# Sort logits from one folded weight table, and turned buckets in a bank shared with the turned sort weights

## The chip, the cores and the metric

One core of a Trainium2 chip runs the whole program. The metric is the device time of one execution in microseconds (us). Three executions of the kernel before took 1110.13, 1110.25 and 1112.09 us, a median of 1110.25. One further execution was recorded by the hardware profiler; all rows below are from it.

## The reference, cut to what matters

x has 16 batches of 256 tokens of 128 features. A layer normalises x, scales and shifts it per batch (h), runs sixteen attention heads of 64 features over it, adds the result, and then runs a mixture of eight experts. Four of the heads attend locally. The other twelve (SH) cut the tokens into 64 buckets of four and mix the buckets by a soft sort before they attend. The change concerns how the logits of that sort are computed:

```python
q = x @ w_q ; k, v = split(x @ w_kv)          # 16 heads of 64
bq, bk, bv = buckets of q, k, v of the last 12 heads   # 64 buckets of 4 tokens
feats = concatenate([bq.sum(2), bk.sum(2)], -1)        # 64 buckets x 128
R = softmax(relu(einsum('bud,bdv->buv', feats, sort_w)))
bk_r = einsum('buv,bvtd->butd', R, bk)                 # buckets mixed by R
bv_r = einsum('buv,bvtd->butd', R, bv)
```

The sum over a bucket and the projections are linear, so with hsum (h summed over each bucket, 64 x 128) the features are hsum @ [w_q, w_k] and the logits are hsum @ [w_q, w_k] @ sort_w. The kernel mixes the buckets of h itself by R (its "mix") and projects the mixed tokens to keys and values.

## The kernel before

Five engines run their own lists of instructions, written out by hand and tied by semaphores. The batches pass through *slots*, slot(-1) to slot(15), one after the other (lines 1596 to 1688 for TensorE); slots 1 to 12 are a loop on the chip. Slot b attends for batch b, prepares keys, values and queries of batch b+1, sorts batch b+2, and does the second norm of batch b-1. Slots -1 to 13 sort; slots 0 to 13 have attention, projection and sorting together; slot 14 attends and projects but has nothing left to sort. Batch 0 is sorted in a prologue. After the slots come the gate, a top-k search and the experts, which the change does not touch.

PSUM has eight banks. Banks 0 to 2 turn as the ring that ScalarE empties: each use ("xT", "mix0", "feat0", ...) takes the next bank, and the list in `a_uses` is their order; `open_a` has TensorE wait until the use three places earlier is emptied (semaphore act_evac). Banks 3 and 4 alternate for what VectorE empties: eight score tiles, the logits "R", four query tiles "Q0" to "Q3", "out"; `open_v` waits for the use two places earlier (vec_evac). Banks 5 and 6 hold turned probabilities.

TensorE's order in a slot is: the turn of the normalised tokens (L1368); four rounds w of two score tiles (L1508 for w = 0, L1511 for the others), the first three followed by a third of the mixing (mix, L1441); in round 2, between scores and mix, the features (L1388), 24 products for twelve heads, each issued twice as every f32 product here; then the turned buckets hb (L1376), which mixing needs one slot later; three own_keys (L1408), three sorted_keys (L1467), the logits R (L1399, twelve products), three more own_keys and queries(0) (L1408), sorted_keys, queries(1) and local keys (L1408), turned probabilities (L1530, L1532) among queries(2) and (3), probability times values (L1548), values (L1476, L1479), second norm (L1566, L1572, L1576), local values (L1451), r_turn, which turns the sort weights (L1429), and the output projection (L1557).

ScalarE copies each ring bank to SBUF in the same order (L1093 is the helper that most of these copies share; L1132 copies the turned sort weights RT), scales the turned tokens into hTt (L1101) and takes the exponentials. VectorE masks the scores (L666, L669), sums them (L673), does the softmax (L683 to L707), takes the logits out of their bank (L642), copies the queries (L713), and multiplies the output by its gate (L726), after which the next slot's scores may start. hsum is VectorE's L632.

The sort weights lie in SBUF as sortw, 128 features by twelve heads by 64; feats, the features, has the same size. In the prologue TensorE turns the condition (L1341), makes the modulation (L1345, L1348), turns batch 0 (L1368), and does features, hb, logits and r_turn for it once. hTt stays in place from one slot's turn to the next one's.

Of the kernel before, what the change touches and what calls it, by code (L numbers as in the profile page):

```python
# [14 lines left out]
P = 128  # L15
NB, NT, D = 16, 256, 128
H, LH, DH = 16, 4, 64
# [37 lines left out]
A_FIRST = ["xT", "feat0", "feat1", "hb", "RT0", "RT1"]  # L55


def a_uses(prep, sort):

    order = ["xT"] * sort  # L60
    order += [f"mix{k}" for k in range(4)] * prep
    order += ["feat0", "feat1"] * sort
    order += [f"mix{k}" for k in (4, 5)] * prep
    order += ["hb"] * sort
    order += ([f"K2{k}" for k in range(6)] + ["KL"] + [f"V2{k}" for k in range(6)] + ["VL0", "VL1"]) * prep
    order += ["RT0", "RT1"] * sort
    return {name: k for k, name in enumerate(order)}
# [18 lines left out]
def adaln_sinkhorn_moe(nc, x_d, wq_d, wkv_d, wout_d, bout_d, sortw_d, gatew_d, w1_d, b1_d, w2_d, b2_d,  # L86
                       ws1_d, bs1_d, ws2_d, bs2_d, c_d, wmod_d, out_d):
    ctx = ExitStack()
    with ctx:
        def sb(name, shape, dt=F32):  # L90
            return ctx.enter_context(nc.sbuf_tensor(name, shape, dt))
# [8 lines left out]
        sortw = sb("sortw", [P, SH, NU])  # L100
# [33 lines left out]
        hb = sb("hb", [P, TPB * D])  # L134
        feats = sb("feats", [P, SH * NU])
        Rx = sb("Rx", [P, SP_, NU])
# [5 lines left out]
        sorts = RT[:].rearrange("p h s t u -> p (h s t u)")[:, 0:SH * NU]  # L142
        mixed_kv = sb("mixed_kv", [P, 3, SH * NT])
        hm = mixed_kv[:, 0, :].rearrange("p (h n) -> p h n", h=SH)
        q_area = sb("q_area", [P, E * FC * D])
# [141 lines left out]
        ln1, ln2 = sem("ln1"), sem("ln2")  # L287

# [783 lines left out]
        def _(act):  # L1072
# [3 lines left out]
            act.dma_start(sortw[:, :, :], sortw_d.rearrange("o h f v -> f (o h) v")).then_inc(sortw_ld, 16)  # L1076
# [4 lines left out]
            a.copy(cT[:, :], bank[7][:, 0:NB]).then_inc(cT_ready, 1)  # L1081
            act.wait_ge(mod_full, 1)
# [28 lines left out]
            def features(use):  # L1111
                for name, out, width in (("feat0", feats[:, 0:512], 512), ("feat1", feats[:, 512:SH * NU], SH * NU - 512)):
                    u, bk = use(name)
                    evac(u, bk, out, bk[:, 0:width])

            def buckets_out(use):
                u, bk = use("hb")
                evac(u, bk, hb[:, :], bk[:, 0:TPB * D])

# [8 lines left out]
            def r_turned(use):  # L1128
                for i, (h0, h1) in enumerate(((0, 4), (4, SP_))):
                    u, bk = use(f"RT{i}")  # L1130
                    act.wait_ge(act_full, u + 1)
                    a.copy(sorts[:, h0 * P:h1 * P], bk[:, 0:(h1 - h0) * P]).then_inc(act_evac, 1)  # L1132

            def mixed(use, parts):
                out = hm.rearrange("p h (u t) -> p h t u", t=W)
                for k in parts:
# [64 lines left out]
            turn(0, *first("xT"))  # L1201
            in_order(0, 1)
            features(first)
            buckets_out(first)
# [6 lines left out]
            def slot(b):  # L1211
# [9 lines left out]
                if prep:  # L1221
                    mixed(use, range(4))
                if sort:
                    features(use)
                if prep:
                    mixed(use, (4, 5))
                if sort:
                    buckets_out(use)
# [107 lines left out]
        def _(pe):  # L1336
# [4 lines left out]
            t_.transpose(bank[7][:, 0:NB], c_act[:, :], ident[0:NB, 0:NB]).then_inc(cT_full, 1)  # L1341
            pe.wait_ge(cT_ready, 1)
# [28 lines left out]
            def buckets(use, turned):  # L1371

                pe.wait_ge(act_evac, turned)
                o = open_a(*use("hb"))
                for T in range(TPB):
                    last = t_.transpose(o[:, T * P:(T + 1) * P], hTt[:, 2 * T:2 * T + 2, :].rearrange("p t u -> p (t u)"),  # L1376
                                        ident[:, :])
                last.then_inc(act_full, 1)

            def features(n, use):  # L1380

                pe.wait_ge(hsum_ready, n + 1)
                for j in range(SH):
                    if j % 8 == 0:
                        o = open_a(*use(f"feat{j // 8}"))
                    h = LH + j
                    for s in range(2):
                        last = t_.matmul(o[s * DH:(s + 1) * DH, (j % 8) * NU:(j % 8 + 1) * NU],  # L1388
                                         lhsT=w_all[:, s * HD + h * DH:s * HD + (h + 1) * DH], rhs=hsum[:, :],
                                         start=True, stop=True)  # L1390
                    if j % 8 == 7 or j == SH - 1:
                        last.then_inc(act_full, 1)

            def sorting(featured, use, bk):

                pe.wait_ge(act_evac, featured)
                o = open_v(use, bk)
                for j in range(SH):
# [187 lines left out]
            pe.wait_ge(w_ld, 32)  # L1586
# [7 lines left out]
            r_turn(0, first)  # L1594

            def slot(b):
# [26 lines left out]
                if sort:  # L1623
                    buckets(use, a_base(b) + au["xT"] + 1)
# [10 lines left out]
                if sort:  # L1635
                    sorting(a_base(b) + au["feat1"] + 1, *vuse("R"))
# [45 lines left out]
                if sort:  # L1682
                    r_turn(m, use)
# [204 lines left out]
```

## Time and profile before

| | |
|---|---|
| median of three executions | 1110.25 us |
| the profiled execution | 1112.91 us |
| its span, first to last instruction | 1111.1 us |
| TensorE busy, of the span | 915.4 us, 82% |
| VectorE busy | 663.0 us, 60% |
| ScalarE busy | 581.2 us, 52% |
| GpSimd busy | 345.3 us, 31% |
| mean granted clock of TensorE | 0.962 |

The span ends some 1.8 us short of the execution's time. Busy shares are means over stages with different limits. A granted clock of 1.00 is TensorE's upper level, 2.4 GHz, and 0.50 its lower, 1.2 GHz. In a timeline a row is a group of equal instructions: start, time from the first to the last, engine, line, operation, tiles and shapes, count; in brackets how long the engine was idle before it, and what released it. Where a row shows two instructions that overlap, the durations of single rows add up to more than the stretch.

### The profile page before, as it was taken

To read this page: it belongs to the slowest core of one execution; us is meant where nothing else is said; L and a number is where in the kernel's file an instruction comes from. 1 tells how busy PE (TensorE), PEld (TensorE's weight loads), DVE (VectorE), ACT (ScalarE), POOL (GpSimd) and SP (SyncE) were. 2 spreads that over 40 slices of the span, in tenths; PEclk is the share of its full clock that TensorE was granted. 3 is DMA by queue.
4 is the path that set the end of the run, shared out by engine and by line. 5 is a ranking of instruction groups with operands and counts; after the bars stand their busy time and mean duration, and the time that the engine had idled before them with its cause. 6 is when DMAs were issued, how large, how long until landed. Compare 5 with 4: busy or idle time off the path is not lost.

```text
span 1111.1 us, 32913 instructions
## 1 busy us (share of the span) xinstructions
PE 915.4 (82%) x11827; PEld 779.2 (70%) x11828; DVE 663.0 (60%) x1902; ACT 581.2 (52%) x1286; POOL 345.3 (31%) x303
## 2 busy tenths in 40 slices
PE   3789999999999999999999999568886777777750
PEld 2568878778778778788788788457775666666650
DVE  6663864955955856856747647647796433333325
ACT  2466666666666566566666666144442444444430
POOL 5011202202202202202202112102223888888871
PEclk9899999999999999999999999789998999999995
DMA  6600000000000000000000002040000333333337
GB/s 192 226 2 2 2 6 5 0 5 5 0 5 5 0 5 0 5 5 0 5 5 0 6 6 87 6 121 1 1 1 16 41 44 42 43 41 44 41 40 229
DMA packets 52989, 35.78 MB, mean 32 GB/s; under 512 B 8836, under 2 KB 48832, under 8 KB 52816
## 3 DMA queue, kind: packets, MB, share of 16 engines
q1 hardware_dynamic: 38304, 23.89, 7.1%
q0 software_dynamic: 12800, 9.83, 6.8%
q10 hardware_dynamic: 1840, 1.44, 0.5%
q8 instruction: 31, 0.51, 0.2%
q14 instruction: 14, 0.11, 0.0%
HBM read 21.69 MB, written 13.46 MB: 32 GB/s over the span
## 4 chain that ended last, share of the span: by engine, by line
PE 48%; DVE 23%; DMA 12%; issue 10%; POOL 2%; ACT 2%; SPq 1%; DVEq 1%; POOLq 0%
PE bank L1479 6%; DMA ffn_sum<-Pe,scatter_at 6%; PE bank L1548 6%; PE bank L1557 5%; PE bank L1511 5%; PE bank L1532 4%; DMA Pe<-ffn_rows,gather_at 4%; PE bank L1441 3%; PE bank L1408 3%; PE bank L1451 3%; DVE Mt L669 2%; DVE Sc L673 2%; PE bank L1838 2%; PE bank L1827 2%; PE bank L1388 2%
## 5 line engine op out<-in xcount | busy, mean ns | idle before, releaser
L1093 ACT COPY mixed_kv<-bank 128x512 f32<-128x512 f32 x288 | 202.6, 769 | 113.1 <-PE bank L1467 49.2
L473 POOL TENSOR_TENSOR Pe<-smask,Sc 128x512 f32<-128x512 f32 x92 | 107.0, 1194 | 401.4 <-DVE Sc L700 401.4
L1408 PE MATMUL bank<-split 128*128 128x256 f32 x768 | 111.9, 292 | 26.8 <-ACT mixed_kv L1093 10.8
L1408 PEld LDWEIGHTS bank<-split 128*128 128x128 f32 x768 | 96.2, 189 | 42.9 <-DVE Rx L642 15.4
L541 POOL DMA_INDIRECT ffn_sum<-Pe,scatter_at x72 | 113.9, 1582 | 27.8 <-issue 20.9
L726 DVE TENSOR_TENSOR x<-bank,gates 128x256 f32<-128x256 f32 x16 | 6.8, 425 | 188.4 <-PE bank L1557 188.4
L1314 ACT ACTIVATE mixed_kv<-bank,biasT 128x128 f32<-128x128 f32 x288 | 82.3, 368 | 59.4 <-PE bank L1827 59.4
L673 DVE TENSOR_REDUCE Sc<-Mt 128x32 f32<-128x512 f32 x96 | 99.7, 1081 | 0.0
L1479 PE MATMUL bank<-w_all,mixed_kv 128*64 128x64 f32 x1536 | 92.3, 222 | 0.0
L1476 PE MATMUL bank<-w_all,hT 128*64 128x512 f32 (+1 forms) x256 | 90.1, 487 | 0.0
L1479 PEld LDWEIGHTS bank<-w_all,mixed_kv 128*64 128x64 f32 x1536 | 89.6, 138 | 0.0
L1838 PE MATMUL bank<-q_area,mixed_kv 128*128 x576 | 83.0, 288 | 0.5 <-ACT mixed_kv L1314 0.5
L1827 PE MATMUL bank<-mixed_kv 128*128 128x128 f32 x576 | 82.2, 287 | 0.0
L531 POOL DMA_INDIRECT Pe<-ffn_rows,gather_at x72 | 70.8, 984 | 33.4 <-DVE gather_at L999 20.9
L1838 PEld LDWEIGHTS bank<-q_area,mixed_kv 128*128 128x128 f32 x576 | 70.6, 193 | 9.4 <-issue 4.7
L994 DVE TENSOR_SCALAR mixed_kv<-w 128x512 f32 x72 | 31.0, 431 | 76.7 <-issue 65.0
L1827 PEld LDWEIGHTS bank<-mixed_kv 128*128 128x128 f32 x576 | 71.4, 195 | 2.2
L478 POOL COPY h2T<-h2c 128x256 f32 (+1 forms) x16 | 6.3, 396 | 208.9 <-ACT h2c L1185 208.9
L1820 PE MATMUL bank<-ident,Pe 128*128 128x128 f32 x72 | 23.8, 330 | 57.6 <-DMA Pe<-ffn_rows,gather_at 57.6
L669 DVE TENSOR_TENSOR Mt<-bank,smask 128x512 f32<-128x512 f32 x96 | 61.8, 687 | 14.9 <-PE bank L1511 14.3
L1511 PEld LDWEIGHTS bank<-mixed_kv,q_area 64*64 64x64 f32 x1536 | 43.6, 136 | 36.8 <-issue 36.8
L1441 PE MATMUL bank<-RT,hb 64*128 64x512 f32 (+1 forms) x256 | 56.2, 536 | 7.2 <-ACT feats L1093 3.5
(241 smaller groups left out, 1884.2 us busy)
## 6 DMA issues: line engine op xcount, KB each, us to landing
ffn_sum<-Pe SPq DMA_DIRECT2D x2, 2112.0 KB, 18.0
gates<-gate_rows SPq DMA_DIRECT2D x1, 2048.0 KB, 10.6
ffn_rows<-h_row SPq DMA_DIRECT2D x16, 128.0 KB, 1.9
w<-in_L_ffn_W_dram SPq DMA_DIRECT2D x1, 2048.0 KB, 8.0
h2T<-ffn_sum SPq DMA_DIRECT2D x4, 512.0 KB, 5.9
w<-ffn_sum SPq DMA_DIRECT2D x4, 512.0 KB, 6.0
out_dram<-x SPq DMA_DIRECT2D x4, 512.0 KB, 3.2
x<-in_L_attn_x_dram SPq DMA_DIRECT2D x2, 768.0 KB, 9.3
```

Source lines behind the costliest of these rows:

```text
L473: nc.gpsimd.tensor_tensor(*spread_of(j), ALU.mult).then_inc(p_ready, 1)
L541: nc.gpsimd.indirect_dma_start(sums_d[k % 2], bass.IndirectOffsetOnAxis(ap=scatter_at[:, k:k + 1], axis=0), y[k], None, compute_op=ALU.add ...
L669: v.tensor_tensor(Mt[:, s, :], bk[:, :], smask[:, :], ALU.mult).then_inc(vec_evac, 1)
L673: v.tensor_reduce(Sc[:, 2 * (w - 1) + s, :, :].rearrange("p g (s j) -> p (g s) j", j=W), Mt[:, s, :].rearrange("p (x u j) -> p x j u", x=2 ...
L1093: a.copy(out, in_).then_inc(act_evac, 1)
L1408: last = t_.matmul(out, lhsT=w_[:, col:col + P], rhs=of_tokens(h_), start=(k == 0), stop=(k == len(parts) - 1))
L1441: last = t_.matmul(o[s][:, at], lhsT=hb[rows, T * P:(T + 1) * P], rhs=sorts[rows, cols], start=True, stop=True)
L1476: last = t_.matmul(o[own:own + GQ, at:at + (h1 - h0) * DH], lhsT=hT[:, W + GQ * g:W + GQ * (g + 1)], rhs=w_all[:, col + h0 * DH:col + h1 * ...
L1479: last = t_.matmul(o[srt:srt + GQ, at + (j - h0) * DH:at + (j - h0 + 1) * DH], lhsT=hm[:, j, GQ * g:GQ * (g + 1)], rhs=w_all[:, col + j * ...
L1511: last[s] = t_.matmul(o[s][c * GQ:(c + 1) * GQ, at * KEYS:(at + 1) * KEYS], lhsT=q, rhs=K2[rows, u - LP, g * KEYS:(g + 1) * KEYS], start=T ...
L1827: last = t_.matmul(bank[k % 2][:, c * P:(c + 1) * P], lhsT=w1_now[k % 3][:, c * P:(c + 1) * P], rhs=rows_T[k % 2], start=True, stop=True)
L1838: last = t_.matmul(bank[2 + k % 2][:, 0:D], lhsT=hid[k % 2][:, c, :], rhs=w2[:, bass.ds(e, 1), c, :].rearrange("p o d -> p (o d)"), start= ...
```

## The change

A table *folded* is made once in the prologue: for each sorted head its query and key weights (128 x 64 each) times the matching half of its sort weights (64 x 64), summed, which gives 128 x 64 for each of twelve heads. The weights are turned on TensorE for that (twelve turns into banks 1, 2 and 4, three copies by ScalarE), and 24 products (K of 64 rows, the two row halves alternating between banks 4 and 7) fill the table. In a slot the logits are then hsum against that table, two products of 384 columns, one to each half of the output partitions. The features, their bank uses, copies and waits go. The turned buckets hb lose their own bank use: r_turn turns them at the end of the slot into the free half of the second RT bank, and ScalarE's one copy of 512 columns takes both; hb lies behind the sort weights in RT. The sort weights are loaded by four DMAs instead of one, into the buffer of feats.

```diff
-A_FIRST = ["xT", "feat0", "feat1", "hb", "RT0", "RT1"]
+A_FIRST = ["xT", "RT0", "RT1"]
     order = ["xT"] * sort
-    order += [f"mix{k}" for k in range(4)] * prep
-    order += ["feat0", "feat1"] * sort
-    order += [f"mix{k}" for k in (4, 5)] * prep
-    order += ["hb"] * sort
+    order += [f"mix{k}" for k in range(6)] * prep
...
-        sorts = RT[:].rearrange("p h s t u -> p (h s t u)")[:, 0:SH * NU]
+        turned_R = RT[:].rearrange("p h s t u -> p (h s t u)")
+        sorts, hb = turned_R[:, 0:SH * NU], turned_R[:, SH * NU:SH * NU + TPB * D]
+        w_turned = mixed_kv[:, 0, 0:SH * P]
...
-            act.dma_start(sortw[:, :, :], sortw_d.rearrange("o h f v -> f (o h) v")).then_inc(sortw_ld, 16)
+            for k in range(2):
+                for s in range(2):
+                    act.dma_start(sortw[s * DH:(s + 1) * DH, k, :, :],
+                                  sortw_d.rearrange("o (j s) f v -> s f (o j) v", s=2)[s, k * DH:(k + 1) * DH, :, :]
+                                  ).then_inc(sortw_ld, 16)
...
             a.copy(cT[:, :], bank[7][:, 0:NB]).then_inc(cT_ready, 1)
+            for i in range(3):
+                act.wait_ge(wqk_full, i + 1)
+                a.copy(w_turned[:, i * 4 * P:(i + 1) * 4 * P], bank[(1, 2, 4)[i]][:, :]).then_inc(wqk_set, 1)
             act.wait_ge(mod_full, 1)
...
             def r_turned(use):
-                for i, (h0, h1) in enumerate(((0, 4), (4, SP_))):
+                for i in range(2):
                     u, bk = use(f"RT{i}")
-                    act.wait_ge(act_full, u + 1)
-                    a.copy(sorts[:, h0 * P:h1 * P], bk[:, 0:(h1 - h0) * P]).then_inc(act_evac, 1)
+                    evac(u, bk, turned_R[:, i * 512:(i + 1) * 512], bk[:, :])
...
             turn(0, *first("xT"))
+            act.wait_ge(fold_full, 2)
+            for s in range(2):
+                last = a.copy(folded[:, s, :], bank[(4, 7)[s]][:, 0:SP_ * NU])
+            last.then_inc(fold_set, 1)
             in_order(0, 1)
-            features(first)
-            buckets_out(first)
             r_exponent(0)
...
             t_.transpose(bank[7][:, 0:NB], c_act[:, :], ident[0:NB, 0:NB]).then_inc(cT_full, 1)
+            pe.wait_ge(w_ld, 32)
+            for i in range(2 * SP_):
+                k, j = i // SP_, i % SP_
+                col = k * HD + (LH + 2 * j) * DH
+                last = t_.transpose(bank[(1, 2, 4)[i // 4]][:, (i % 4) * P:(i % 4 + 1) * P], w_all[:, col:col + P], ident[:, :])
+                if i % 4 == 3:
+                    last.then_inc(wqk_full, 1)
             pe.wait_ge(cT_ready, 1)
...
-            def sorting(featured, use, bk):
+            def sorting(n, use, bk):
+                pe.wait_ge(hsum_ready, n + 1)
-                pe.wait_ge(act_evac, featured)
                 o = open_v(use, bk)
-                for j in range(SH):
-                    last = t_.matmul(o[(j % 2) * NU:(j % 2 + 1) * NU, (j // 2) * NU:(j // 2 + 1) * NU],
-                                     lhsT=feats[:, j * NU:(j + 1) * NU], rhs=sortw[:, j, :], start=True, stop=True)
+                for s in range(2):
+                    last = t_.matmul(o[s * NU:(s + 1) * NU, 0:SP_ * NU], lhsT=hsum[:, :], rhs=folded[:, s, :],
+                                     start=True, stop=True)
                 last.then_inc(vec_full, 1)
...
-            def r_turn(n, use):
+            def r_turn(n, use, token_turned):
+                pe.wait_ge(act_evac, token_turned)
                 pe.wait_ge(r_ready, n + 1)
...
+                    if h1 == SP_:
+                        for T in range(TPB):
+                            last = t_.transpose(o[:, (2 + T) * P:(3 + T) * P],
+                                                hTt[:, 2 * T:2 * T + 2, :].rearrange("p t u -> p (t u)"), ident[:, :])
                     last.then_inc(act_full, 1)
...
-            features(0, first)
-            buckets(first, 1)
-            pe.wait_ge(sortw_ld, 16)
-            sorting(3, 0, vbank[0])
+            pe.wait_ge(wqk_set, 3)
+            pe.wait_ge(sortw_ld, 64)
+            for j in range(SP_):
+                for k in range(2):
+                    for s in range(2):
+                        rows, i = slice(s * DH, (s + 1) * DH), k * SP_ + j
+                        last = t_.matmul(bank[(4, 7)[s]][:, j * NU:(j + 1) * NU], lhsT=w_turned[rows, i * P:(i + 1) * P],
+                                         rhs=sortw[rows, k, j, :], start=(k == 0), stop=(k == 1))
+                        if j == SP_ - 1 and k == 1:
+                            last.then_inc(fold_full, 1)
+            pe.wait_ge(fold_set, 1)
+            sorting(0, 0, vbank[0])
...
                         scores(w, (vuse(f"S{2 * w}"), vuse(f"S{2 * w + 1}")))
-                    if sort and w == 2:
-                        features(m, use)
                     if prep and w < 3:
                         mix(w, use)
-                if sort:
-                    buckets(use, a_base(b) + au["xT"] + 1)
...
                 if sort:
-                    sorting(a_base(b) + au["feat1"] + 1, *vuse("R"))
+                    sorting(m, *vuse("R"))
...
-                    r_turn(m, use)
+                    r_turn(m, use, a_base(b) + au["xT"] + 1)
```

## Rows read from the trace of the kernel before

**Rows 1.** The page, chain that ended last, by line, share of the span.
```profile
PE bank L1479 6%; DMA ffn_sum<-Pe,scatter_at 6%; PE bank L1548 6%; PE bank L1557 5%; PE bank L1511 5%; PE bank L1532 4%; DMA Pe<-ffn_rows,gather_at 4%; PE bank L1441 3%; PE bank L1408 3%; PE bank L1451 3%; DVE Mt L669 2%; DVE Sc L673 2%; PE bank L1838 2%; PE bank L1827 2%; PE bank L1388 2%
```

**Rows 2.** Timeline of VectorE, slot 6, first half.
```profile
319.39 0.42 DVE L726 TENSOR_TENSOR x<-bank,gates 128x256 f32<-128x256 f32 x1 [11.73 <-PE bank L1557]
...
322.85 1.29 DVE L669 TENSOR_TENSOR Mt<-bank,smask 128x512 f32<-128x512 f32 x2 [0.78 <-PE bank L1511]
...
326.06 1.27 DVE L669 TENSOR_TENSOR Mt<-bank,smask 128x512 f32<-128x512 f32 x2
...
329.37 1.29 DVE L669 TENSOR_TENSOR Mt<-bank,smask 128x512 f32<-128x512 f32 x2
...
336.56 0.90 DVE L707 TENSOR_TENSOR Lx<-Lx,l_inv 128x576 f32<-128x576 f32 x1
```

**Rows 3.** Timeline of TensorE, slot 6, first half.
```profile
320.62 1.13 PE L1441 MATMUL bank<-RT,hb 64*128 64x512 f32 x4
...
325.31 1.62 PE L1388 MATMUL bank<-hsum,w_all 128*64 128x64 f32 x48
...
328.21 1.10 PE L1511 MATMUL bank<-mixed_kv,q_area 64*64 64x128 f32 x32
...
330.47 1.33 PE L1408 MATMUL bank<-split 128*128 128x256 f32 x9 [0.78 <-ACT mixed_kv L1093]
...
333.07 0.87 PE L1399 MATMUL bank<-sortw,feats 128*64 128x64 f32 x24
...
335.85 1.52 PE L1467 MATMUL bank<-mixed_kv,w_all 128*64 128x256 f32 x12
337.98 1.69 PE L1408 MATMUL bank<-split 128*128 128x256 f32 x12 [0.62 <-DVE Rx L642]
...
340.47 0.98 PE L1408 MATMUL bank<-split 128*128 128x256 f32 x6 [0.36 <-DVE q_area L713]
```

**Rows 4.** Timeline of VectorE in slot 14, which sorts nothing.
```profile
664.69 1.29 DVE L669 TENSOR_TENSOR Mt<-bank,smask 128x512 f32<-128x512 f32 x2 [1.28 <-PE bank L1511]
...
678.20 0.91 DVE L707 TENSOR_TENSOR Lx<-Lx,l_inv 128x576 f32<-128x576 f32 x1
```

**Rows 5.** Chain of waits in order of time, end of slot 6: start, us, what.
```profile
357.80 0.66 PE bank L1429 x6
```

**Rows 6.** Timeline of ScalarE in slot 6, copies of two mix tiles.
```profile
328.31 2.02 ACT L1093 COPY mixed_kv<-bank 128x512 f32<-128x512 f32 x2 [0.94 <-PE bank L1441]
```

**Rows 7.** Timeline of TensorE behind the slots, three idles in brackets.
```profile
799.96 0.68 PE L1769 MATMUL bank<-upper_incl,Rd 128*128 128x128 f32 x4 [1.89 <-DVE Rd L902]
...
808.76 0.52 PE L1789 MATMUL bank<-Lx,Mt 128*128 128x130 bf16 x6 [2.05 <-DVE Mt L939]
...
870.28 0.33 PE L1820 MATMUL bank<-ident,Pe 128*128 128x128 f32 x1 [2.36 <-DMA Pe<-ffn_rows,gather_at]
```

**Rows 8.** Busy time by stretch, columns as headed; PEclk is the granted clock.
```profile
core 0: us, PE busy (x) PEld busy (x) DVE busy (x) ACT busy (x) POOL busy (x), PEclk, DMA share, GB/s
320.00:362.60 42.60, 39.93 (x618) 33.71 (x618) 27.85 (x62) 26.71 (x48) 7.38 (x7) 1.00 0.01 3
...
794.50:797.80 3.30, 3.30 (x32) 3.30 (x31) 3.20 (x6) 1.89 (x8) 2.78 (x3) 1.00 0.00 0
801.40:804.70 3.30, 3.30 (x18) 3.30 (x17) 2.94 (x11) 1.41 (x5) 0.00 (x0) 0.50 0.00 0
808.80:812.10 3.30, 3.18 (x33) 2.80 (x34) 3.30 (x11) 1.35 (x5) 2.37 (x2) 1.00 0.03 5
870.30:873.60 3.30, 3.30 (x26) 3.02 (x26) 0.93 (x5) 1.56 (x6) 2.69 (x3) 1.00 0.35 48
```

**Rows 9.** Timeline of TensorE, prologue and slot -1.
```profile
8.98 1.86 PE L1345 MATMUL bank<-cT,Mt 128*128 128x16 f32 x8 [4.72 <-DMA Mt<-in_L_wmod_dram]
...
21.73 2.83 PE L1388 MATMUL bank<-hsum,w_all 128*64 128x64 f32 x48 [5.16 <-DVE hsum L632]
...
36.28 2.08 PE L1441 MATMUL bank<-RT,hb 64*128 64x512 f32 x4 [1.21 <-ACT mixed_kv L1093]
...
44.39 1.30 PE L1408 MATMUL bank<-split 128*128 128x256 f32 x9 [1.84 <-ACT hb L1093]
```

**Rows 10.** Timeline of VectorE, the prologue's logits.
```profile
26.69 0.56 DVE L642 TENSOR_SCALAR Rx<-bank 128x384 f32<-128x384 f32 x1 [3.46 <-PE bank L1399]
```

More of the change, by code:

```diff
@@ L99, in adaln_sinkhorn_moe @@
         wo = sb("wo", [P, HP, D])
-        sortw = sb("sortw", [P, SH, NU])
+        folded = sb("folded", [P, 2, SP_ * NU])
         ident = sb("ident", [P, P])
@@ L133, in adaln_sinkhorn_moe @@
         hsum = sb("hsum", [P, NU])
-        hb = sb("hb", [P, TPB * D])
         feats = sb("feats", [P, SH * NU])
+        sortw = feats[:, :].rearrange("p (k j v) -> p k j v", k=2, j=SP_)
         Rx = sb("Rx", [P, SP_, NU])
@@ L287, in adaln_sinkhorn_moe @@
         ln1, ln2 = sem("ln1"), sem("ln2")
+        wqk_full, wqk_set, fold_full, fold_set = (sem(n) for n in ("wqk_full", "wqk_set", "fold_full", "fold_set"))
         split_step, hlo_ready = sem("split_step"), sem("hlo_ready")
@@ L1109, in in_order @@
                 a.copy(hT_hi.rearrange("p (u t) -> p u t", t=W), hTt[:].rearrange("p t u -> p u t")).then_inc(hT_ready, 1)
[L1111 to L1118, printed above, removed]
             def r_exponent(n):
@@ L1128, in r_turned, with mixed @@
             def r_turned(use):
-                for i, (h0, h1) in enumerate(((0, 4), (4, SP_))):
+                for i in range(2):
                     u, bk = use(f"RT{i}")
-                    act.wait_ge(act_full, u + 1)
-                    a.copy(sorts[:, h0 * P:h1 * P], bk[:, 0:(h1 - h0) * P]).then_inc(act_evac, 1)
-            def mixed(use, parts):
+                    evac(u, bk, turned_R[:, i * 512:(i + 1) * 512], bk[:, :])
+            def mixed(use):
                 out = hm.rearrange("p h (u t) -> p h t u", t=W)
-                for k in parts:
+                for k in range(6):
                     u, bk = use(f"mix{k}")
@@ L1221, in slot @@
                 if prep:
-                    mixed(use, range(4))
-                if sort:
[L1224 to L1228, printed above, removed]
+                    mixed(use)
                 if prep:
@@ L1369, in turn @@
                 last.then_inc(act_full, 1)
[L1371 to L1380, printed above, removed]
-                pe.wait_ge(hsum_ready, n + 1)
-                for j in range(SH):
[L1384 to L1392, printed above, removed]
-            def sorting(featured, use, bk):
-                pe.wait_ge(act_evac, featured)
+            def sorting(n, use, bk):
+                pe.wait_ge(hsum_ready, n + 1)
                 o = open_v(use, bk)
-                for j in range(SH):
-                    last = t_.matmul(o[(j % 2) * NU:(j % 2 + 1) * NU, (j // 2) * NU:(j // 2 + 1) * NU],
-                                     lhsT=feats[:, j * NU:(j + 1) * NU], rhs=sortw[:, j, :], start=True, stop=True)
+                for s in range(2):
+                    last = t_.matmul(o[s * NU:(s + 1) * NU, 0:SP_ * NU], lhsT=hsum[:, :], rhs=folded[:, s, :],
+                                     start=True, stop=True)
                 last.then_inc(vec_full, 1)
@@ L1585, in _ @@
             pe.wait_ge(graw_done, 1)
-            pe.wait_ge(w_ld, 32)
-            features(0, first)
-            buckets(first, 1)
-            pe.wait_ge(sortw_ld, 16)
-            sorting(3, 0, vbank[0])
+            pe.wait_ge(wqk_set, 3)
[10 more added lines that the diff above has]
+            sorting(0, 0, vbank[0])
             pe.wait_ge(small_ld, 16 * 4)
@@ L1593, in _ @@
             t_.transpose(bank[7][:, E:E + (E + 1) * FC], brow[:, :], ident[0:(E + 1) * FC, 0:(E + 1) * FC]).then_inc(wT_full, 1)
-            r_turn(0, first)
+            r_turn(0, first, 1)
             def slot(b):
@@ L1618, in slot @@
                         scores(w, (vuse(f"S{2 * w}"), vuse(f"S{2 * w + 1}")))
-                    if sort and w == 2:
-                        features(m, use)
                     if prep and w < 3:
                         mix(w, use)
-                if sort:
-                    buckets(use, a_base(b) + au["xT"] + 1)
                 if prep:
```

## The prediction

> **What bounds the kernel now.** The page's chain by line [rows 1] names fifteen lines: eleven are TensorE's, two VectorE's, two DMA, none above 6%, so the limit changes from stretch to stretch and one share decides nothing. I then read one slot of the loop, b = 6, on VectorE [rows 2] and TensorE [rows 3]; the thirteen others with sorting repeat it. It has two halves. From 322.85, when the first sorted scores reach VectorE, until about 340.4, VectorE goes from one instruction to the next (L669, L673, the softmax, the sort logits of L642, the first query copy), and TensorE is the one that waits: for L642 at 337.98 (0.62 us) and for the query copy at 340.47 (0.36) [rows 3]. From 340.47 on TensorE runs without a pause until the output projection ends, and VectorE sits 11.73 us for it at L726 [rows 2]. What the change takes from TensorE, the feature products (L1388) and the logits (L1399), lies in the first half, where TensorE waits for VectorE. What it adds lies in the second half.
>
> **Sum for one slot.** Removed from TensorE: 48 matmuls at L1388, 1.62 us, the two turns of the buckets at L1376, and the wait of mix(2) for ScalarE's feature copy. L1399 goes from 24 matmuls, 0.87 us, to four instructions (two products, each issued twice, as everywhere in f32) of 384 columns. The trace has no such shape: four of 512 columns that share the array by rows take 1.13 us (L1441 at 320.62 [rows 3]), an upper end; L1388, which writes alternate column halves, takes 1.62/48 = 0.034 us for 64 columns, six times that for 384, 0.8 for four, and half of that if the two halves overlap, 0.4. I take 0.7, nearest to L1388's form. What does the slot gain? Only what VectorE waited for. Scores(3) end at 329.31 and VectorE's third L669 starts at 329.37: it arrives as VectorE is ready. How much the wait costs is shown by the one slot that has attention and projections but no sorting, hence no features [rows 4]: from its first L669 to the end of L707 it takes 14.42 us (664.69 to 679.11), against 14.61 (322.85 to 337.46) [rows 2]. So 0.19 us a slot is to be had, and after it VectorE's own work bounds. The bounds are 0 and 0.19; I take 0.19, since features are what the two slots differ in there.
>
> Added: two more turns in r_turn, in the second half, on the path. Six turns at L1429 take 0.66 us of the chain [rows 5], 0.11 each, so +0.22 a slot. The wait for the turned tokens that r_turn gains was met at the head of the same slot; behind it stand the output projection and the next slot's turn, which so wait no longer. ScalarE's second RT copy grows from 256 to 512 columns; it runs beside the 32 matmuls of the output projection (L1557), and without that cover would cost up to half a 512-column copy, 1.01/2 = 0.5 us [rows 6]. The feature and bucket copies that ScalarE loses lay in the first half, where VectorE bounds. Net: 0.22 - 0.19 = +0.03 a slot, +0.4 us in 14 slots (bounds +0.03*14 and 0.22*14 = 3.1).
>
> **Where the freed time goes.** It becomes one wait of TensorE. Without L1388, mix(2) follows scores(2) at 325.4 and ends at 326.5; scores(3) wait for the second L669 of the pair that starts at 326.06, which ends at 327.33 [rows 2], and run 327.5 to 328.6 (1.10 us [rows 3]). own_keys then start at 328.6, not at 330.47: mix5's copy was what they waited for, and ScalarE has it done by 328.3 (two copies of 1.01 us [rows 6] from 326.2, when the first of mix(2)'s two results stands). The block from own_keys to the second sorted_keys is dense, 330.47 to 337.37, 6.9 us; less 0.2 for the logits it ends at 335.3. The next, queries(1), needs the bank that L642 empties, and that comes at 337.98 less VectorE's 0.19, 337.8. **TensorE is idle for 2.5 us in every slot, where it was idle for 0.62** (bounds 2.2 and 2.8, by the price of the logits).
>
> **What that idle does to the clock.** In the loop the granted clock is 1.00 (one slot in [rows 8]; the others read the same). Later in the trace there are three idles of this size after and before dense matmuls: 1.89, 2.05 and 2.36 us [rows 7]. After the first, which ends at 799.96, the stretch 801.4 to 804.7 ran at 0.50, TensorE's lower level of 1.2 GHz; after the two others the stretches 808.8 to 812.1 and 870.3 to 873.6 ran at 1.00 [rows 8]. So an idle that is shorter than ours can take the clock, and need not. The price: 18 matmuls in 3.3 us at 0.50, against 32 of like tiles in 3.3 us at 1.00 [rows 8], 14 times 0.103 us = 1.44 us of TensorE's work. After our idle come 1.69 us of queries(1) and local keys, then 0.36 us of slack at 340.47 [rows 3], then the half that TensorE bounds; 1.44 - 0.36 = 1.1 us a slot is lost. In how many of 14? By the rows between none and all; one in three of the shorter idles would be five. As ours is longer than all three, I take ten: +11 us (five: 5.5, fourteen: 15).
>
> The Trainium skill, page "TensorE: Matmul & The Clock Gate", section "HAM oscillation — how this bites in real kernels", tells of a kernel whose waits between bursts of matmuls send the clock back to half each time. Taken so, all fourteen slots would pay and the time would be 4 us above my forecast; the trace agrees in one idle of three [rows 8].
>
> **The prologue.** Before: features at 21.73, logits, and VectorE takes them at 26.69 [rows 9, 10]. After: 12 turns of weights as soon as they land, ahead of the modulation matmuls (L1345), which start at 8.98 and now some 2.8 us later (12 at 0.23, L1345's pace); their first user is ScalarE's scaling of the first turn, which TensorE ends at 16.57 (21.73 less its idle of 5.16 [rows 9]), so this is free; were that cover gone it would cost 2.8 once. ScalarE issues three more DMAs with SiLU queued behind them; TensorE's 4.72 us of idle ahead of L1345 for a DMA of its own [rows 9] cover that. Then 48 fold matmuls from 16.6, no such row: at L1388's 0.059 each they take 2.8, at L1345's 0.23 (full width of weights) 11.2; I take 0.13, 6.2 us, to 22.8, as each loads 128 columns but streams only 64. Two copies of 384 columns on ScalarE (0.9) and the logits at this slower pace (1.3) give 25.0 against 26.69: -1.7, with ends -3.7 (the sums of the tokens are there at 21.73 [rows 9], plus the logits) and +4. Two more turns (0.5) and the wider copy (0.2) take 0.7 back: -1.0.
>
> The skill's same page, section "Part 3: Packing small matmuls — row/col tiling", lets matmuls on different row halves run at the same time. By it the fold would take half, 3.1 us. The rows don't show it for row halves: four matmuls of 512 columns on alternate halves take 1.13 us, a full stream each [rows 3].
>
> In slot -1, mix(2) no longer waits for the feature copy but for mix2's, up to 1.6 us sooner (one and a half copies of 1.01 [rows 6]); but mix(1) at 36.28 ran at half pace (2.08 against 1.13), and only after the dense features did own_keys (44.39, 9 in 1.30) run at the full one (9 in 1.33) [rows 3, 9]. Without features the slow stretch may last into own_keys, some 3 us of work at half pace. Ends -1.6 and +2.5; I take 0. Prologue in all: -1.0 (-5 to +6).
>
> **Rivals.** (1) *The clock holds*: the idle costs nothing, as after 2.05 and 2.36 us. Then +0.4 - 1.0: 0.6 below now, 1109.7, with 1105 to 1114 by the prologue's ends. For it: the clock is 1.00 in all 14 slots, and two idles of three left it so. Against: it must hold nearly every time; from the third slot that loses it (3 * 1.1 = 3.3, less 0.6) the kernel is measurably slower, so that is where this rival ends. (2) *The chain of waits is to be taken at its word*: it lists L1388 for 2% of the span [rows 1], about 20 us. If all of that were truly to be had, 1110.25 - 20 - 1 + 3 for the added turns gives 1092. For it: the chain; against: slot 14, which has no features and gains 0.19. (3) *The clock falls and stays*: the slow stretch lasts twice as long, 2.5 us a slot in all fourteen: +35, 1145. Against: after 804.7 the full clock was back.
>
> **How the numbers follow.** The profiled execution took 1112.91 us with a span of 1111.1; the median of the runs shown is 1110.25, 2.7 less, and since all terms are differences I add them to the median. Forecast: +0.4 + 11 - 1.0 = +10.4, 1120.7; its own range, five to fourteen falls and the prologue's ends, is 1112 to 1131. Chances: forecast 0.55, (1) 0.32, (2) 0.07, (3) 0.06. The range that should hold eight times in ten leaves out (2), (3) and the far ends of (1): 1107 to 1131. A measurement of this kernel tells 0.2%, 2.2 us, from no change. Slower by more: the forecast 0.54, (3) 0.06 and 0.04 of (1), 0.64. Within: 0.14 of (1) and 0.01 of the forecast, 0.15. Faster by more: (2) and 0.14 of (1), 0.21.
>
> **What would show it.** In the profile after: an idle of about 2.5 us before L1408 in each slot, released by L642; granted clock below 1.00 in the slots (0.96 or less), and L1408 or the probability turns behind the idle at nearly twice their time; the third L669 of a slot on the heels of L673; eight turns in r_turn at 0.88. The forecast is wrong if the loop's clock stays at 1.00, if the idle is shorter than the shortest of the three [rows 7], or if the slot shortens by more than 0.2 us.

## The result, and the profile after

The kernel after takes 1120.16 us, a median of eight runs (1118.41 to 1121.64); the kernel before took 1112.57 us in eight runs of the same measurement (1110.13 to 1115.72). The ratio is 1.0065, with an interval of 1.0049 to 1.0080: slower by 0.65%. The profiled execution took 1120.61 us with a span of 1118.9. TensorE is busy for 908.2 us of it, 7.2 us less than before. So work was taken away, and the time rose.

Where it rose is read from the starts of three rows of VectorE's timeline and the end of the span, in the one profiled execution of each kernel.

| stretch | before | after | difference |
|---|---|---|---|
| start to the first L666 (prologue and slot -1) | 65.34 | 67.11 | +1.8 |
| from there to L726 of slot 14 (slots 0 to 13) | 595.79 | 604.61 | +8.8 |
| from there to L833, behind the slots | 82.78 | 83.78 | +1.0 |
| from there to the end of the span | 367.2 | 363.4 | -3.8 |

The slots carry it. TensorE's timeline of slots 5 and 6 after (start, time, engine, line, operation, tiles, count, idle before it and its releaser; L1385 makes keys, queries and local keys, L1376 the logits, L1493 the scores):

```profile
299.94 1.70 PE L1385 MATMUL bank<-split 128*128 128x256 f32 x12 [2.35 <-DVE Rx L642]
...
302.43 0.98 PE L1385 MATMUL bank<-split 128*128 128x256 f32 x6 [0.35 <-DVE q_area L713]
...
319.60 0.82 PE L1407 MATMUL bank<-ident,Rd 128*128 128x128 f32 x6
320.25 0.38 PE L1411 MATMUL bank<-ident,hTt 128*128 128x128 f32 x2
...
332.31 1.10 PE L1493 MATMUL bank<-mixed_kv,q_area 64*64 64x128 f32 x32 [1.00 <-DVE Mt L669]
...
336.07 0.81 PE L1376 MATMUL bank<-folded,hsum 128*64 128x384 f32 x4
...
342.66 2.93 PE L1385 MATMUL bank<-split 128*128 128x256 f32 x12 [2.34 <-DVE Rx L642]
```

Ahead of queries(1), where 0.62 us of idle stood [rows 3], there are now 2.35, with the same releaser, in slot after slot. The view of waits on TensorE sums them (us in all, times, longest):

```profile
PE bank L1385 <- DVE Rx L642: 32.7, 14, 2.4
```

The twelve matmuls behind the idle took 1.70 us in slot 5 and 2.93 in slot 6. The windows (length, busy time and count of each engine, granted clock, DMA share) show why:

```profile
core 0: us, PE busy (x) PEld busy (x) DVE busy (x) ACT busy (x) POOL busy (x), PEclk, DMA share, GB/s
300.00:342.40 42.40, 38.17 (x550) 31.71 (x550) 27.51 (x61) 25.76 (x44) 7.05 (x8) 1.00 0.01 3
342.60:345.90 3.30, 3.24 (x15) 3.16 (x16) 3.02 (x5) 0.79 (x2) 3.30 (x4) 0.50 0.00 0
346.00:386.80 40.80, 36.65 (x541) 30.45 (x539) 25.35 (x58) 25.09 (x43) 4.60 (x6) 1.00 0.01 3
```

In slot 6 the granted clock was 0.50, TensorE's lower level, right behind the idle; in slot 5 it held, and after slot 6's stretch it was back. Nine of the 14 slots with sorting show such a stretch; before, none did (slot 6 is in [rows 8]). VectorE's L726 ends a slot, and its starts give a slot's length:

```profile
324.24 0.42 DVE L726 TENSOR_TENSOR x<-bank,gates 128x256 f32<-128x256 f32 x1 [11.95 <-PE bank L1539]
...
367.81 0.42 DVE L726 TENSOR_TENSOR x<-bank,gates 128x256 f32<-128x256 f32 x1 [11.96 <-PE bank L1539]
```

This slot took 43.57 us. Slots that kept the clock took 42.70 to 42.73 (before: 42.67 to 42.70, and 42.95 for the last with sorting), the nine others 43.57 to 43.77. The thirteen intervals from L726 to L726 are slots 1 to 13 (slot 0 kept the clock). They add up to 564.03 us against 555.14; less the 0.03 in each by which the full-clock slots grew, the nine losses of the clock ("falls" from here on) cost (8.89 - 0.4)/9 = 0.94 us each. Nine is the count of one execution: over the eight, the mean granted clock went from 0.938 to 0.955, and the profiled one has 0.955.

### The profile page after: what moved, and what is told of

Its sections match the earlier page's. It is cut to its first block, busy times and chain, and to the rows that moved or that the text cites. A ratio compares the mean times of both kernels' runs of the same rounds, so it can differ in the third digit from the quotient of the medians.

```text
span 1118.9 us, 30750 instructions
## 1 busy us (share of the span) xinstructions
PE 908.2 (81%) x10799; PEld 766.2 (68%) x10800; DVE 660.6 (59%) x1902; ACT 568.2 (51%) x1243; POOL 345.3 (31%) x303
## 3 DMA queue, kind: packets, MB, share of 16 engines
q10 hardware_dynamic: 1888, 1.44, 0.5%
## 4 chain that ended last, share of the span: by engine, by line
PE 46%; DVE 24%; issue 13%; DMA 11%; POOL 2%; ACT 1%; SPq 1%; DVEq 1%; POOLq 0%
PE bank L1461 6%; DMA ffn_sum<-Pe,scatter_at 6%; PE bank L1530 6%; PE bank L1385 5%; PE bank L1539 5%; PE bank L1514 4%; DVE Mt L669 4%; DMA Pe<-ffn_rows,gather_at 4%; DVE Sc L673 3%; PE bank L1433 2%; PE bank L1423 2%; PE bank L1493 2%; PE bank L1823 2%; PE bank L1812 2%; PE bank L1512 2%
## 5 line engine op out<-in xcount | busy, mean ns | idle before, releaser
L1385 PE MATMUL bank<-split 128*128 128x256 f32 x768 | 123.0, 311 | 37.9 <-DVE Rx L642 32.7
L1385 PEld LDWEIGHTS bank<-split 128*128 128x128 f32 x768 | 106.7, 209 | 61.2 <-DVE Rx L642 39.1
L726 DVE TENSOR_TENSOR x<-bank,gates 128x256 f32<-128x256 f32 x16 | 6.8, 425 | 193.9 <-PE bank L1539 193.9
L1493 PEld LDWEIGHTS bank<-mixed_kv,q_area 64*64 64x64 f32 x1536 | 43.4, 134 | 51.6 <-issue 51.6
L1493 PE MATMUL bank<-mixed_kv,q_area 64*64 64x128 f32 x1536 | 53.9, 278 | 22.1 <-DVE Mt L669 20.8
L669 DVE TENSOR_TENSOR Mt<-bank,smask 128x512 f32<-128x512 f32 x96 | 61.8, 688 | 13.7 <-PE bank L1493 13.7
```

Source lines behind the costliest of these rows:

```text
L669: v.tensor_tensor(Mt[:, s, :], bk[:, :], smask[:, :], ALU.mult).then_inc(vec_evac, 1)
L1385: last = t_.matmul(out, lhsT=w_[:, col:col + P], rhs=of_tokens(h_), start=(k == 0), stop=(k == len(parts) - 1))
L1493: last[s] = t_.matmul(o[s][c * GQ:(c + 1) * GQ, at * KEYS:(at + 1) * KEYS], lhsT=q, rhs=K2[rows, u - LP, g * KEYS:(g + 1) * KEYS], start=T ...
```

## The experiments

Theory: the work taken away lay where TensorE waits for VectorE, so it came back as one idle of 2.35 us, and this idle takes the clock. Rivals: the slots are longer by themselves (added turns, wider copy); any idle will do, whatever its length; VectorE's order is what matters, and the clock plays no part. A slot's length below is always the distance of two L726.

**Fill the idle.** The added matmuls (24, each issued twice) write what nothing reads, to bank 6 while it is free; the kernel's own work is unchanged.

```diff
+            def filler(b):
...
+                for j in range(24):
+                    s, h = j % 2, j // 2
+                    t_.matmul(ptbank[1][s * DH:(s + 1) * DH, (h % 8) * NU:(h % 8 + 1) * NU],
+                              lhsT=w_all[:, s * HD + (LH + h) * DH:s * HD + (LH + h + 1) * DH], rhs=hsum[:, :],
+                              start=True, stop=True)
...
+                    if att and sort:
+                        filler(b)
                     queries(1, *vuse("Q1"))
```

> The changed kernel with 48 useless matmuls (the shape of the old features, 1.6 us) put into TensorE's 2.35 us idle ahead of queries(1) in slots 0 to 13; their result is overwritten. Theory (the idle takes the clock, 9 slots of 14 at 0.9 us each): the idle shrinks to about 0.7 us, the granted clock stays at 1.00 in all slots, and the time falls by about 8 us to within 0.3% of the kernel before (1112 to 1115). Rival A (the loss is the two added turns and the prologue, the clock falls while TensorE has slack anyway): no gain, 1119 or more. Rival B (it is TensorE's useful load per slot or its kinds of matmul that count, not the idle): clock still falls, 1119 or more.

Measured: 1112.25 us (1108.82 to 1114.44), ratio 0.9997 [0.9982, 1.0013]. The timeline of TensorE with the filler, slot 6:

```profile
337.21 1.57 PE L1591 MATMUL bank<-hsum,w_all 128*64 128x64 f32 x48
339.74 1.70 PE L1385 MATMUL bank<-split 128*128 128x256 f32 x12 [0.96 <-DVE Rx L642]
```

The idle is 0.96 us, no slot loses the clock, and the slots take 42.71 to 42.76, but for the last with sorting (42.91; before 42.95). Useless work gave back the 8 us that removed work had cost. So the longer slots come from the clock, not from the turns or the copy.

**Half of it.** The same with half as many matmuls.

> The changed kernel with half as many useless matmuls (24 instead of 48) ahead of queries(1) in slots 0 to 13, so the idle there is about 1.6 us, between the 0.96 of the whole filler, which had no fall, and the 2.35 of the changed kernel, which had nine. Theory (the length of the idle decides how often the clock falls): fewer than nine falls, zero to four, 0.9 us each, so 1112 to 1116, clock 0.964 or more. Rival (it is not the length, any matmul in the idle's place will do): none, 1112. Rival (a fall needs only an idle above 1 us or so, whatever its length): nine or more, 1120.

Measured: 1109.65 us (1107.56 to 1111.94), ratio 0.9982 [0.9968, 0.9997]. The timeline of slot 6:

```profile
336.11 0.87 PE L1591 MATMUL bank<-hsum,w_all 128*64 128x64 f32 x24
338.62 1.70 PE L1385 MATMUL bank<-split 128*128 128x256 f32 x12 [1.65 <-DVE Rx L642]
```

With 1.65 us of idle no slot lost the clock; with 2.35, nine of 14 did. So an idle of any length will not do. The 2.6 us between this kernel and the whole filler are not in the slots (42.70 to 42.78), and the two intervals overlap.

**Break the idle up.** TensorE makes the local keys ahead of queries(1), into a bank that is already free; ScalarE copies them ahead of the exponential of the sort logits.

```diff
+                    local_keys(use)
                     queries(1, *vuse("Q1"))
-                    local_keys(use)
```

> The changed kernel with the local keys (0.85 us of TensorE) issued before queries(1) instead of behind them, so that they fall into the idle; same work in all. Theory: the one idle of 2.35 us becomes two or three of at most 1.2 us, the clock stays at 1.00 in the slots, time 1112 to 1115. Rival A: 1119 or more. Rival C (the sum of idle in the stretch counts, not whether it lies in one piece): the clock still falls in several slots, 1117 or more.

Measured: 1118.03 us (1115.46 to 1124.49), ratio 1.0058 [1.0037, 1.0078]. This missed. The timeline of TensorE with the local keys first, slot 6:

```profile
339.92 0.98 PE L1385 MATMUL bank<-split 128*128 128x256 f32 x6 [0.24 <-ACT mixed_kv L1100]
342.02 0.98 PE L1385 MATMUL bank<-split 128*128 128x256 f32 x6 [1.13 <-DVE Rx L642]
344.50 0.98 PE L1385 MATMUL bank<-split 128*128 128x256 f32 x6 [1.06 <-DVE q_area L713]
```

One window of the same kernel, in the next slot (columns as above):

```profile
387.80:390.90 3.10, 3.10 (x16) 3.00 (x16) 0.80 (x2) 0.58 (x1) 1.72 (x2) 0.50 0.00 0
```

The work moved forward bought nothing: the wait for the query copy (L713) grew from 0.36 [rows 3] to 1.06 us. And four slots lost the clock, at some 1.55 us each (44.29 against 42.73). So one unbroken idle is not needed; three waits close together can take it as well, less often.

**Take that wait away too.** VectorE empties the bank of queries(0) right after L642, ahead of the rest of the softmax; `r_relu` is L642 by itself.

```diff
                 if sort:
-                    r_start(m, *use("R"))
+                    r_relu(*use("R"))
                 if prep:
-                    for k in range(HP // 2):
+                    queries_out(0, *use("Q0"))
+                if sort:
+                    r_start(m, *use("R"))
+                if prep:
+                    for k in range(1, HP // 2):
                         queries_out(k, *use(f"Q{k}"))
```

The first run has both orders on the kernel after, the second both on the kernel before, the third VectorE's order alone on the kernel after.

> As the run with local keys first, and VectorE copies queries(0) out right after it has emptied the logits' bank, before the maximum and the subtraction of the logits (1.1 us). Theory (in the first half of a slot VectorE bounds, and what is lost there is the way to the first query copy): queries(2) start some 1.2 us earlier in each of 14 slots, time about 1097 (1094 to 1102), clock 1.00. Rival: VectorE's order does not matter as its sum of work stays: 1112 to 1115.

> The kernel before (features and all) with the same two changes of order. Theory: TensorE's first half, with the features in it, now ends at about the time at which VectorE is ready, so queries(2) start about 1.0 us earlier a slot: about 1099 (1096 to 1104), some 2 us behind the changed kernel in the same order, so that the folded table is worth little there too. Rival (with VectorE out of the way the features are on the path in full): 1105 or more, 8 us or more behind the changed kernel in the same order.

> The changed kernel with VectorE's new order alone: the first query copy ahead of the rest of the sort logits' softmax; TensorE's order is left, so its idle of 2.35 us ahead of queries(1) stays. Theory (the idle takes the clock, and the 0.36 us of slack at the query copy is what cushions each fall): a slot at full clock shortens by 0.36 to 42.36 us, but the falls stay in about nine slots of 14 and each now costs 1.2 to 1.4 us instead of 0.9: 1120 - 14*0.36 + 9*0.35 = 1118, clock 0.955. Rival (VectorE's order alone is what took 1120 to 1097, the clock plays no part): a slot of 41.6 us, 1097 to 1100.

Measured: 1096.56 us (1095.62 to 1097.89), ratio 0.9859 [0.9841, 0.9877], with a slot of 41.55 to 41.61 and no falls; 1099.0 us (1098.02 to 1100.73), 0.9881 [0.9865, 0.9898], with 41.52 to 41.55 and none; and 1112.8 us (1111.56 to 1114.9), 1.0009 [0.9996, 1.0021]. Slot 6 of the first, in VectorE's timeline (L726 is L728 there):

```profile
315.03 0.42 DVE L728 TENSOR_TENSOR x<-bank,gates 128x256 f32<-128x256 f32 x1 [11.95 <-PE bank L1546]
...
356.60 0.42 DVE L728 TENSOR_TENSOR x<-bank,gates 128x256 f32<-128x256 f32 x1 [11.95 <-PE bank L1546]
```

The two orders gain on either kernel, as they shorten what TensorE still has to do once L642 is done. The change itself gains nothing in these slots (41.58 against 41.53); the 2.4 us between the two medians are not the slots', and their intervals overlap. VectorE's order alone left the idle where it was, in TensorE's timeline of that kernel:

```profile
339.60 2.58 PE L1392 MATMUL bank<-split 128*128 128x256 f32 x12 [2.36 <-DVE Rx L642]
```

Eight of 14 slots lost the clock, and each fall cost 1.55 us (43.67 against 42.12). In the kernel after a fall cost 0.94: there 0.35 us of wait for the query copy, seen in slot 5 above, took part of it up; the other 0.26 were not traced. The rival by which VectorE's order alone does it and the clock plays no part is out: its slot of 41.6 us did not come. The slots at full clock came out shorter than expected, 42.12 instead of 42.36, so the time was 5 us under the theory's; what the further 0.24 are was not followed up.

**Give the turned buckets their own bank again.** The folded table stays; the two turns stand behind scores(3) and go to bank 6, with a ScalarE copy of their own.

```diff
-                    if h1 == SP_:
+                    if h1 == SP_ and buckets_too:
                         for T in range(TPB):
...
+                if sort:
+                    buckets(b, a_base(b) + au["xT"] + 1)
```

> The change without its shared bank: the folded table stays, but in the slots the buckets are turned by themselves behind scores(3), in bank 6 and with a ScalarE copy of their own, so in the half in which TensorE waits for VectorE; r_turn is back to six turns. Theory (the two added turns lie on the path at 0.11 us each, and the clock's falls follow from the idle ahead of queries(1)): 14 * 0.22 = 3.1 us less than the changed kernel even if as many slots lose the clock, 1117; the turns also take 0.2 to 0.4 us off the idle (about 2.0 instead of 2.35), and for each slot of the nine that then keeps the clock another 0.9 us goes, so 1109 to 1117. A slot at full clock takes 42.5 us from L726 to L726 (42.72 in the changed kernel). Rival (the turns are hidden, only the idle counts): a full-clock slot stays at 42.7, and with nine falls the time is 1120.

Measured: 1116.34 us (1114.45 to 1118.66), ratio 1.0032 [1.0017, 1.0046]. A slot at full clock takes 42.48 to 42.57, 0.2 less than after; eight slots fell. The turns are on the path in the second half, as priced. In the first they take no idle away, in the timeline of slot 6:

```profile
331.83 0.44 PE L1413 MATMUL bank<-ident,hTt 128*128 128x128 f32 x2
332.02 1.31 PE L1392 MATMUL bank<-split 128*128 128x256 f32 x9
...
341.17 1.77 PE L1392 MATMUL bank<-split 128*128 128x256 f32 x12 [2.30 <-DVE Rx L643]
```

From the start of scores(3) to that of own_keys it is 1.23 us (330.79 to 332.02), in the half filler's kernel without the turns 1.17 (328.25 to 329.42). They fill a gap; here the expectation of 2.0 us was off, and with it the hope for fewer falls.

**Both orders with the buckets apart.**

> Both new orders (local keys ahead of queries(1), first query copy ahead of the rest of the sort logits' softmax) with the folded table, but the turned buckets by themselves behind scores(3) instead of in r_turn. Theory (the two turns cost 0.21 us a slot where TensorE bounds, as 42.51 against 42.73 us of a slot at full clock showed, and nothing where it waits): a slot takes 41.37 us instead of the 41.58 with the shared bank, 14 * 0.21 = 2.9 us less than that kernel's 1096.6, so 1093.7, ratio 0.983; the slots keep the full clock, as the two idles of 0.24 and 1.13 us are not longer. Rival (with these orders the first half has no room left): the slot stays at 41.58, 1096.6, ratio 0.986. Rival (the clock falls in some slots, as it did with idles of 0.24, 1.13 and 1.06 us): 1 us and more for each, 1097 to 1105.

Measured: 1093.25 us (1088.37 to 1094.52), ratio 0.9817 [0.9795, 0.9838], a slot of 41.32 to 41.38, no falls, as expected. This beats the kernel before by 1.8% and the kernel after by 2.4%. TensorE's timeline of this kernel, behind the second sorted_keys (local keys, then queries(1)):

```profile
329.79 0.97 PE L1399 MATMUL bank<-split 128*128 128x256 f32 x6 [0.21 <-ACT mixed_kv L1108]
331.90 0.98 PE L1399 MATMUL bank<-split 128*128 128x256 f32 x6 [1.14 <-DVE Rx L643]
333.07 0.96 PE L1399 MATMUL bank<-split 128*128 128x256 f32 x6
```

Of the 2.35 us of idle 1.35 are left, and no wait for a query copy follows in this slot. With the orders put right the folded table does pay in the slots: 41.36 against 41.53.

**The prologue.** The filler in slot -1 alone, where the features stood.

```diff
+                    if not att and w == 2:
+                        pe.wait_ge(hsum_ready, m + 1)
+                        filler(0)
                     if prep and w < 3:
                         mix(w, use)
```

> The changed kernel with 48 useless matmuls of 64 columns in slot -1 alone, between mix(1) and mix(2), where the features stood before; the slots 0 to 13 are left as they are. Theory (the prologue's part of the loss is that slot -1, without the features, stays at half clock until about 49 us): mix(2) is back from 2.08 to 1.13 us, own_keys from 2.26 to 1.30, and VectorE's first L666 comes at 64.5 to 65 us instead of 67.11; the time is 2 to 2.5 us less than the changed kernel's, about 1118, with the slots' falls left. Rival (the loss comes from the later landing of x and from the fold): the filler changes nothing or adds its own length, first L666 at 67 to 69, 1120 to 1122.

Measured: 1118.99 us (1115.03 to 1122.57), ratio 1.0053 [1.0031, 1.0075]. Against the kernel after this is inconclusive in time, and the profile speaks against the expectation: the first L666 comes at 67.10, as without the filler. TensorE's timeline of slot -1 in the kernel after:

```profile
35.80 2.08 PE L1423 MATMUL bank<-RT 64*128 64x512 f32 x4 [1.22 <-ACT mixed_kv L1100]
39.09 2.08 PE L1423 MATMUL bank<-RT 64*128 64x256 f32 x8 [1.21 <-ACT mixed_kv L1100]
43.38 2.26 PE L1385 MATMUL bank<-split 128*128 128x256 f32 x9 [2.21 <-ACT mixed_kv L1100]
```

And with the filler in slot -1:

```profile
37.82 2.83 PE L1591 MATMUL bank<-hsum,w_all 128*64 128x64 f32 x48
40.58 1.60 PE L1423 MATMUL bank<-RT 64*128 64x256 f32 x8
44.42 1.80 PE L1385 MATMUL bank<-split 128*128 128x256 f32 x9 [2.24 <-ACT mixed_kv L1100]
```

The filler ran at half pace itself (granted clock 0.50 from 37.8 to 40.5) and put mix(2) back by 1.5 us; the clock rose within mix(2) (0.70 over it), and over the first own_keys behind the idle of 2.24 it was 0.66. So it paid as much as it earned. That slot -1 runs at half pace in the kernel after is plain (2.26 us for nine matmuls, 1.30 in [rows 9]), though the granted clock of that profile reads 1.00 from 42.3 to 49.0; the half filler's reads 0.59 there, with the same times. This run doesn't prove that the features alone had prevented it. The half filler's kernel has the prologue of the kernel after, and its timeline shows mix(1) at full pace:

```profile
35.68 1.13 PE L1423 MATMUL bank<-RT 64*128 64x512 f32 x4 [1.23 <-ACT mixed_kv L1100]
```

There the first L666 comes at 65.99, so the same code differs by 1.1 us between two executions.

## Why the prediction was right, and where it was not

The forecast of 1120.7 us against 1120.16 has its sign and mechanism from steps that the runs bear out, but that the totals lie 0.5 us apart is luck. The rise was forecast as 10.4 us and measured as 7.6; it was added to 1110.25, a median of three executions, where eight give 1112.57. In the profiles the terms miss by -2.5 us (falls), +2.8 (prologue, of which 1.1 is an early x in the one profile before), +1.0 (slots 14 and 15) and -3.8 (behind them).

- **Slot's own work.** +0.03 was predicted. Slots at full clock rose by 0.03 (42.715 against 42.683 on average). The two parts are there singly: from the first L669 to the end of L707 VectorE takes 14.44 us (327.70 to 342.14) against 14.61 before, a gain of 0.17 for 0.19; the turns cost 0.2 for 0.22.
- **Logits.** 0.7 us was taken, 0.81 measured: the 0.8 that L1388's form gave with no overlap of the two halves.
- **The idle.** 2.5 us was predicted, 2.35 measured, with the releaser named, L642.
- **The falls.** Ten at 1.1 us were predicted, nine at 0.94 found in the profiled execution. That ten came so near is luck, as the rows left it between none and all. The filler shows that the idle is the cause. The price was built as 1.44 of work less 0.36 of slack; without the slack it measured 1.55. The Trainium skill, page "TensorE: Matmul & The Clock Gate", section "HAM oscillation — how this bites in real kernels", tells of a kernel that loses the clock ahead of every burst, behind waits that are longer than these. The fourteen falls that the prediction made of it did not come: here it was nine of 14.
- **The rivals.** The first, by which the clock holds, is out with nine stretches at 0.50. The third, by which it stays low, is out with 1.00 from 346.0 on; yet a slow stretch need not end after some 3 us, as in slot 15, which doesn't sort, the clock was at 0.50 from 706 to 722 us in the kernel before already. The chain of waits, at its word worth 20 us for L1388, was wrong here: with the clock held by the half filler, where L1388's work is gone from the path and half its count stands in the idle instead, the whole change is worth 2.4 us (1109.65 against 1112.09).
- **The prologue: mis-sized.** -1.0 was predicted, +1.8 measured. Up to mix(0) it gained less than thought: L642 comes 1.13 us earlier (25.56), not 1.7, and mix(0) 0.5 (32.51 against 33.00). But the profile before is the odd one of the eleven here: x landed about a microsecond sooner than in the ten others, and TensorE's first turn of tokens stands at 15.88, in the others at 16.97 to 16.99. VectorE's wait for x before:

```profile
6.38 0.49 DVE L600 BATCH_NORM_STATS2 stats<-x 128x6 f32<-128x128 f32 x2 [4.45 <-DMA x<-in_L_attn_x_dram]
```

  And in the kernel before with both orders, which has the old loads and the features too:

```profile
7.41 0.49 DVE L600 BATCH_NORM_STATS2 stats<-x 128x6 f32<-128x128 f32 x2 [5.49 <-DMA x<-in_L_attn_x_dram]
```

  There L642 comes at 27.63, mix(0) at 33.94 and the first scores reach VectorE at 66.51. Against that profile the kernel after gains 2.07 at L642 and 1.43 at mix(0), more than was predicted, and up to the first scores the loss is 0.6 instead of 1.8. The fold took 5.39 us of the 6.2 allowed, in TensorE's timeline after:

```profile
17.59 5.39 PE L1574 MATMUL bank<-feats,mixed_kv 64*128 64x64 f32 x48
23.97 1.55 PE L1376 MATMUL bank<-folded,hsum 128*64 128x384 f32 x4 [0.99 <-ACT folded L1201]
```

  The Trainium skill's "Part 3: Packing small matmuls — row/col tiling", on the same page, would have halved the estimate of 6.2 to 3.1 us; the trace does not agree, at 0.112 us a matmul where half would be 0.065. The term that failed is slot -1, taken as 0 between -1.6 and +2.5: from mix(0) to the first L666 it cost 1.8 + 0.5 = 2.3 in this profile (2.0 against the kernel before with both orders), and 1.1 in the half filler's, where the first L666 came 1.12 us sooner. The slow stretch did last into own_keys, as the words beside the upper end have it; that the missing features are the reason was not shown, and the choice of the middle was not argued.
- **Behind the slots with sorting: not foreseen.** The +1.0 up to L833 stands in code that is the same: slot 15 takes 35.55 us from L726 to L726 against 33.48, with the clock at 0.50 from 718 to 738 us after and from 706 to 722 before, and 1.1 us come back from there to L833. The rest, 3.8 us shorter, is the same code too, and part of it is again the clock. The idle of 1.89 that took the clock before [rows 7, 8] is 1.88 after, and did not take it, in TensorE's timeline after:

```profile
810.45 0.68 PE L1754 MATMUL bank<-upper_incl,Rd 128*128 128x128 f32 x4 [1.88 <-DVE Rd L902]
```

  The window behind it, after (columns as above):

```profile
811.90:815.20 3.30, 3.27 (x30) 3.08 (x29) 2.93 (x11) 2.22 (x9) 0.00 (x0) 1.00 0.00 0
```

  VectorE's wait for the result (L930, released by L1778 before and L1763 after) fell from 2.13 to 0.75 us, and L930 follows L925 1.4 us sooner. VectorE's timeline before:

```profile
806.75 0.17 DVE L930 CAST Lx<-bank 128x2 bf16<-128x2 f32 x1 [2.13 <-PE bank L1778]
```

  And after:

```profile
815.86 0.17 DVE L930 CAST Lx<-bank 128x2 bf16<-128x2 f32 x1 [0.75 <-PE bank L1763]
```

  A further 1.1 us lie in the top-k search, between L833 and this idle; the remaining 1.3 were not traced. The eleven profiles all have this idle, 1.87 to 1.89 us long. Behind it the clock is at half in three (before, before with both orders, and after with local keys first, where the stretch reads 0.52) and full in eight. As one of the three has the folded table, the change does not decide it, and neither does the length.

## What to carry to other kernels

Ask of removed work where its time goes: if the engine waits there anyway, the work comes back as a wait, and a longer wait of TensorE can cost the clock of the work behind it. Filler gave the loss back here; more was to be had from the order: look at what is late at the end of that wait, move work that is ready into it, and let the engine it waits for give up its banks first; here the two orders took 2.1% off the kernel after (1096.56 against 1120.16) and 1.2% off the kernel before. A move into a stretch where the engine waits gains only what it takes off the other stretch, as the two turns' 0.2 us a slot show.

## What the runs showed of the hardware

- The granted clock fell behind idles of 2.35 us in nine slots of 14 (in the three other profiles with this one idle, in eight, eight and ten), behind 1.65 and 0.96 in none, and behind three of 0.24, 1.13 and 1.06 with 0.98 us of matmuls between them in four. Two of 0.21 and 1.14 took it in none.
- Matmuls that nobody reads held it: 0.87 us of them in each slot were worth some 10 us of the kernel's time (1109.65 against 1120.16), of which nine falls at 0.94 are 8.5.
- One idle in the same code, 1.87 to 1.89 us long, took the clock in three profiles of eleven, so a count of falls from one profile is a sample.
